# Dealing the maxima products of an attention stage over its score slots by weighted places, at most three to a place

**Profiler page.** The page is one execution under the profiler, slowest core; times in us unless marked ns, Lnnn a source line. Parts: engine busy times, 40 slices in busy tenths (PEclk is TensorE's granted clock), DMA queues, the critical chain, the costliest instruction groups (busy, mean ns, idle before and its releaser), DMA issues.

```text
span 770.8 us, 9718 instructions
## 1 busy us (share of the span) xinstructions
PE 740.6 (96%) x3570; PEld 513.1 (67%) x3570; DVE 451.4 (59%) x1017; ACT 360.7 (47%) x606; POOL 265.7 (34%) x215
## 2 busy tenths in 40 slices
PE   6999998999999999999998899999999999999996
PEld 4468887888888788788876455555555454343884
DVE  5667875421211424611668898777887888234685
ACT  3545655433343433332320555555565666887122
POOL 2665556654358565433500301012100103021233
PEclk9999999999999999999999999999999999999998
DMA  8902001252322232220593870001000000000011
GB/s 331 371 28 97 1 1 41 110 185 82 108 95 85 82 123 82 82 83 0 87 150 46 104 106 3 1 2 54 3 1 1 2 1 1 15 0 1 1 55 55
DMA packets 15988, 51.55 MB, mean 67 GB/s; under 512 B 2435, under 2 KB 3331, under 8 KB 14534
## 3 DMA queue, kind: packets, MB, share of 16 engines
q1 hardware_dynamic: 15942, 50.95, 23.8%
HBM read 41.11 MB, written 2.10 MB: 56 GB/s over the span
## 4 chain that ended last, share of the span: by engine, by line
PE 82%; DVE 8%; POOL 3%; DMA 3%; issue 2%; ACT 1%; SPq 0%; POOLq 0%; DVEq 0%
PE psum L1335 10%; PE psum L1337 9%; PE psum L1336 9%; PE psum L1582 8%; PE psum L1495 8%; PE psum L1594 8%; PE psum L1366 7%; PE psum L1368 7%; PE psum L1367 7%; PE psum L1340 4%; DMA qt<-ql 3%; DVE psum L797 2%; POOL wo_raw L1217 2%; PE psum L1585 2%; DVE rowmax L801 2%
## 5 line engine op out<-in xcount | busy, mean ns | idle before, releaser
L1156 ACT ACTIVATE probs<-psum 128x512 f32<-128x512 f32 x288 | 160.9, 603 | 90.6 <-PE psum L1582 58.5
L1175 POOL TENSOR_TENSOR rstd<-ve,mhalf 128x1 f32<-128x1 f32 x64 | 37.1, 579 | 324.8 <-DVE ve L623 316.1
L1495 PE MATMUL psum<-kt,qt 112*128 112x512 f32 (+3 forms) x384 | 129.8, 395 | 3.6 <-DMA qt<-ql 1.5
L801 DVE TENSOR_REDUCE rowmax<-psum 128x1 f32<-128x512 f32 (+2 forms) x176 | 113.7, 685 | 23.0 <-PE psum L1495 11.0
L1210 POOL TENSOR_TENSOR wf_lo<-wf_raw,wf_hi 128x1536 fp32r<-128x1536 f32 x28 | 98.1, 3504 | 74.4 <-ACT wf_hi L949 74.3
L1582 PE MATMUL psum<-qt,kt 112*128 112x512 f32 x288 | 120.0, 439 | 2.1 <-DVE mt_lo L774 1.6
L1582 PEld LDWEIGHTS psum<-qt,kt 112*128 112x128 f32 x288 | 53.2, 189 | 62.2 <-ACT probs L1156 50.0
L695 DVE TENSOR_TENSOR hid<-silu,psum 128x512 f32<-128x512 f32 x28 | 19.2, 687 | 127.3 <-PE psum L1368 116.3
L1495 PEld LDWEIGHTS psum<-kt,qt 112*128 112x128 f32 x384 | 70.4, 193 | 29.9 <-DVE rowmax L797 10.3
L797 DVE CUSTOM_DVE_ANT_0 psum<-psum,late 128x512 f32<-128x512 f32 (+1 forms) x128 | 77.5, 647 | 18.2 <-PE psum L1495 17.3
L1366 PE MATMUL psum<-mt_hi,wf_hi 128*128 128x512 f32 x224 | 87.6, 391 | 0.3 <-PE psum L1337 0.3
(11 more groups left out here) (158 smaller groups left out, 1302.7 us busy)
## 6 DMA issues: line engine op xcount, KB each, us to landing
wf_raw<-in_wf SPq DMA_DIRECT2D x28, 768.0 KB, 4.4
wo_raw<-in_wo SPq DMA_DIRECT2D x9, 1024.0 KB, 12.5
x<-in_x SPq DMA_DIRECT2D x8, 256.0 KB, 8.1
wq_raw<-in_wq SPq DMA_DIRECT2D x8, 256.0 KB, 4.7
qt<-qh SPq DMA_DIRECT2D x8, 256.0 KB, 11.7
qt<-mt_hi SPq DMA_DIRECT2D x8, 256.0 KB, 11.9
out<-x SPq DMA_DIRECT2D x8, 256.0 KB, 2.0
we_raw<-in_we SPq DMA_DIRECT2D x4, 382.0 KB, 7.0
```

The source lines that it names most:

```text
L801: dve.tensor_reduce(rowmax[:, b, part, q, j:j + nh], s1_bank(use)[:, 0:nh * kw].rearrange("p (h k) -> p h k", h=nh), X, ALU.max)\
L1156: act.activation(probs[:, use % P_BUFS, :], s2_bank(use), ACT.Exp).then_inc(p_ready, 1)
L1495: ins = pe.matmul(dst[:, i * kw:(i + 1) * kw], qt[0:STK, j + i, cols(t)], kt[:, q, k0:k0 + kw], start=(i == 0), stop=not diagonal, skip_gr ...
```

**Timings so far.**

| | before |
|---|---|
| time, median of 3 runs | 770.21 us (769.7 to 770.87) |
| the profiled execution's own time | 773.18 us |
| its span in the trace | 770.8 us |
| PE busy | 740.6 us (96%) |
| PEld (weight loads, beside PE) | 513.1 us (67%) |
| DVE (VectorE) busy | 451.4 us (59%) |
| ACT (ScalarE) busy | 360.7 us (47%) |
| POOL (GpSimd) busy | 265.7 us (34%) |
| chain that ended last | PE 82%, DVE 8%, POOL 3%, DMA 3% |

**Computes.**

```python
    B, S, H = hidden_states.shape           # 1, 1024, 512
    qkv = hidden_states @ Wqkv
    q = qkv[..., :nH * d].reshape(B, S, nH, d)
    k = qkv[..., nH * d:nH * d + d]
    v = qkv[..., nH * d + d:]
    scores = jnp.einsum('bqhd,bkd->bhqk', q, k) * scale
    alibi = slopes[:, None, None] * (pos_k - pos_q).astype(jnp.float32)
    scores = jnp.where(causal[None, None], scores + alibi[None], NEG_INF)
    probs = jax.nn.softmax(scores, axis=-1)
    attn = jnp.einsum('bhqk,bkd->bqhd', probs, v).reshape(B, S, H)
    return attn @ Wo
...
    x = x + _layernorm(_L1_attn_ref(_layernorm(x, axis=-1), L1_attn_Wqkv, L1_attn_Wo), axis=-1)
    x = x + _layernorm(_L1_ffn_ref(_layernorm(x, axis=-1), ...), axis=-1)
```

**Patch.** Before, the number of maxima products for a place was the same everywhere within a stretch: those still due for the most pressing tile, divided by the places left. Now each place has a weight (`gap`): 0.5, plus 1.2 for the place ahead of a value batch (the third of a slot), plus 0.45 or 0.7 for the place ahead of a turn or a projection step. A place gets products by its weight, at most three (`S1_BUFS`). The order and the number of the products stay. The list `sums` says which value batches stand in a slot; with `PAIRED_FROM = NT`, `paired` is true for no tile, so each slot still holds the one batch of the slot before.

```diff
+PAIRED_FROM = NT
...
+def paired(t):
+
+    return PAIRED_FROM <= t < NT - 1
...
-    slots = [[t, kb, p, None, None, None] for t in range(NT) for p in range(2) for kb in range(t + 1)]
+    slots = [[t, kb, p, None, None, None, []] for t in range(NT) for p in range(2) for kb in range(t + 1)]
...
+    waiting = []
+    for n in range(scores):
+        t, kb, p = slots[n][0:3]
+        waiting.append((n, t, kb, p))
+        if kb == t or not paired(t) or kb % 2:
+            slots[n + 1][6] += waiting
+            waiting = []
...
-    for n in range(4 * (start[NT - 1] - LEAD)):
-        even = max((due[t] - done) / (4 * (start[t] - LEAD) - n) for t in range(2, NT) if 4 * (start[t] - LEAD) > n)
-        credit += even
-        take = min(int(credit + 1e-6), len(left))
...
+    gap = [0.5] * (4 * scores)
+    for n in range(scores):
+        gap[4 * n + 2] += 1.2 * len(slots[n][6])
+        for place, steps in enumerate(slots[n][4]):
+            for t, step in steps:
+                if step[:-1] in ("turn", "project") and 4 * n + place:
+                    gap[4 * n + place - 1] += 0.45 if step[:-1] == "turn" else 0.7
+    left = row_maxima_order()[len(sum(early_maxima_order(), [])):]
+    due = [left.index((t, len(score_pieces(t)))) + 1 if t >= 2 else 0 for t in range(NT)]
+    done, credit = 0, 0.0
+    for n in range(4 * (start[NT - 1] - LEAD)):
+        even = max((due[t] - done) / sum(gap[n:4 * (start[t] - LEAD)]) for t in range(2, NT) if 4 * (start[t] - LEAD) > n)
+        credit += even * gap[n]
+        take = min(int(credit + 1e-6), S1_BUFS, len(left))
...
-                    if g == 3 and before is not None:
-                        values(*before)
+                    if g == 3:
+                        for summed in sums:
+                            values(*summed)
```

More of the change, by code:

```diff
@@ L164, in row_maxima_order @@
     return order
+def paired(t):
+    return PAIRED_FROM <= t < NT - 1
 def attention_slots():
-    slots = [[t, kb, p, None, None, None] for t in range(NT) for p in range(2) for kb in range(t + 1)]
+    slots = [[t, kb, p, None, None, None, []] for t in range(NT) for p in range(2) for kb in range(t + 1)]
     scores = len(slots)
     for e in range(2 * (NT + 2)):
-        slots.append([None, None, None, None, None, e])
+        slots.append([None, None, None, None, None, e, []])
     for slot in slots:
@@ L185, in attention_slots @@
         slot[4] = [[] for g in range(5)]
-    start = [t * (t + 1) for t in range(NT)]
-    left = row_maxima_order()[len(sum(early_maxima_order(), [])):]
-    due = [left.index((t, len(score_pieces(t)))) + 1 if t >= 2 else 0 for t in range(NT)]
-    done, credit = 0, 0.0
-    for n in range(4 * (start[NT - 1] - LEAD)):
-        even = max((due[t] - done) / (4 * (start[t] - LEAD) - n) for t in range(2, NT) if 4 * (start[t] - LEAD) > n)
-        credit += even
-        take = min(int(credit + 1e-6), len(left))
[L196 to L201, removed]
+    waiting = []
[5 more added lines that the diff above has]
+            waiting = []
+    start = [t * (t + 1) for t in range(NT)]
     enter, busy, at = [], set(), 0
@@ L237, in attention_slots @@
             slots[turn3[t] + after][4][place].append((t, step))
+    gap = [0.5] * (4 * scores)
[12 more added lines that the diff above has]
+        take = min(int(credit + 1e-6), S1_BUFS, len(left))
+        credit -= take
+        slots[n // 4][3][n % 4] = left[:take]
+        left = left[take:]
+        done += take
+    for last in left:
+        slots[start[NT - 1] - LEAD][3][0].append(last)
     assert turn3[NT - 1] + 1 < scores + 2 * (NT - 1)
@@ L932, in experts @@
                            .then_inc(x_ready[3], 1)
-            for t, kb, p, after, steps_back, e in slots:
+            for t, kb, p, after, steps_back, e, sums in slots:
                 for g in range(4):
@@ L1671, in _ @@
             batch = 0
-            before = None
-            for t, kb, p, after, steps_back, e in slots:
+            for t, kb, p, after, steps_back, e, sums in slots:
                 if kb == 0 and p == 0:
@@ L1684, in _ @@
                         s1_item(*item)
-                before = (batch, t, kb, p) if t is not None else None
                 batch += t is not None
```

**Outcome.** About level: a run takes 0.49% more time than it did.

| | before | after |
|---|---|---|
| time, median of 8 runs | 769.75 us (768.17 to 770.87) | 773.72 us (770.69 to 776.04) |
| ratio, 95% interval | | 1.0049 (1.0027 to 1.0070) |
| the profiled execution's own time | 773.18 us | 775.86 us |
| its span | 770.8 us | 772.9 us |
| PE / DVE / ACT busy | 740.6 / 451.4 / 360.7 us | 741.2 / 457.2 / 357.9 us |

The kernel became 0.5% slower.

What follows compares the result with a forecast made beforehand. TensorE was taken to bound the kernel where the change acts, with VectorE close behind. Winning back a third of 13 us of bank waits gave 770.2 - 4.4 = 765.8 us, range 761.0 to 770.5 us.

Steps and rivals of the forecast that it cites:

- puts two or three ahead of the value batch: In each slot, maxima products go ahead of the value batch, whose 1.4 us, with the score product behind, need no VectorE.
- the estimated 13 us of waits for a maxima bank: TensorE's idle time ahead of weight loads over the stage of about 220 us; a third was expected back, 4.4 us.
- The way named for a slower end: Second and third product ahead of the batch find banks unread: 0.1 us in each of 53 slots, 775.5 us; slower: 0.15.

**Why the prediction was wrong.**

The forecast was 765.8 us, 4.4 us under the kernel before; the changed kernel took 773.72 us, 4.0 us over it.

**What made the kernel slower: an item for which the forecast had no term.** One of the 274 items dealt did it: the transpose of the last tile's maxima. The new weights put it, as the third item of its place, ahead of a value batch that was ready, and it waits for VectorE: 2.27 us, where it had waited 0.97 us behind that batch. Moved back behind the batch, with the rest of the change left in, it gives 771.01 us beside 770.57 us for the kernel before (ratio 1.0009, 0.9995 to 1.0023); moved ahead of the batch in the kernel before, with nothing else changed, it gives 773.45 us (1.0047, 1.0028 to 1.0065), against 1.0049 for the whole change. In the traces the cost is about 3.1 us: 1.4 us of longer wait, and 1.7 us because the granted clock is at half for 3.41 us behind it. What the change lost beyond that is within the noise of these runs. The forecast's sum has nothing for this: it took all that is put ahead of a batch for products, which wait for a bank and no more.

The Trainium skill bears on this in "TensorE: Matmul & The Clock Gate", section "Step-by-step: what each phase is for": TensorE can pull weight loads forward, while the matmuls themselves stay in program order. The trace agrees on the order: the batch's matmuls start 0.2 us after the transpose's start, at 655.10 us, though their inputs were there. Their weight loads weren't pulled forward here; they start at 655.10 us too.

**The step that failed: "puts two or three ahead of the value batch".** The change weights the place ahead of a value batch with 1.2, and the forecast gave this a win of 4.4 us, a third of the estimated 13 us of waits for a maxima bank, since VectorE needs nothing from the 1.4 us of the batch and the product behind it. It is the other way round. TensorE has to issue all three before it reaches the batch, 0.23 us apart, and with three banks the third starts only when VectorE, at 0.69 us each and with other steps between, has read the one three before. With this weight alone, and those for turns and projection steps at 0, the kernel was 10.3 us slower than before (780.90 us, ratio 1.0130), with waits of up to 1.11 us for the third product, and moving just the third of each three behind its batch brought it to 771.51 us. The batch covers VectorE's backlog only if TensorE gets to it without waiting, and three in a row make it wait.

**The other term that was missing: the weights for turns and projection steps.** The forecast gave them no number. Alone, with the weight for the value batch at 0, they made the kernel 5.8 us faster (764.73 us, ratio 0.9918, 0.9891 to 0.9946), and the waits of the maxima products' weight loads for VectorE fell from 17.1 to 7.3 us over 425 to 660 us. They move maxima products out of the plain slots, where VectorE couldn't follow, into the slots with 12 projection matmuls, that is, by an estimate from the 0.24 us between their starts, about 12 x 0.24 = 2.9 us of TensorE's time in which VectorE can catch up. That this is why they win is read from the traces and not tested by itself. So the waits were there to be won (17.1 us where the forecast put 13 us); it named the wrong part of the change for them.

**How the two meet.** Without the transpose the changed kernel is at the time of the kernel before (1.0009). The effects of the parts don't add up (10.3 - 5.8 = 4.5 us): with both weights only 13 slots have three ahead of the batch, and not 35. Nor was a wait less a gain in time: from the 7th to the 51st value batch of the changed kernel the idle time ahead of the maxima products' weight loads was 4.4 us less than before, and the stretch took 186.2 us for 186.1 us. Idle time ahead of the score products grew by 3.2 us, mostly for ScalarE, since products moved ahead of the batches leave score products standing directly behind one another, and ahead of the earlier transposes by 2.0 us; that these two ate the gain is read from the traces and not tested. Why both weights together still stand 5 us above the step weights alone, even with no three ahead of a batch (770.08 us for 764.73 us), is open; over that same stretch the traces show 4.8 us more of the maxima products' waits for VectorE in the former.

**The way named for a slower end.** That the second and third product ahead of the batch find their banks unread and hold up the values was the forecast's rival: it named the mechanism, at 0.1 us in each of 53 slots, 775.5 us. The weight for the value batch alone shows it, at 9.4 us over 35 slots. That the changed kernel came within 2 us of 775.5 us is luck: there nearly all of the loss came from one slot, since a transpose waits for more than a bank: for the last two maxima and four more VectorE steps, 2.27 us at once.

**What can be seen in the trace of before.** The transpose's wait of 0.97 us stood in its waits, with VectorE's chain behind it, and the dealing says which item comes last: with no maxima product after it, nothing but the batch can cover that chain. Working out where the new weights put this item would have shown the wait. The half clock behind it could be feared but not counted on: the trace of before has it right behind a standstill of 2.37 us that ends at 126.2 us.

**What to carry to other kernels.**

Ahead of work that is ready, put only what can be issued without waiting; what depends on a slow consumer belongs behind it; here filling all three buffers at once was already one too many. Where producer and consumer run at different speeds, deal the producer's items by the time that other work gives the consumer, that is into the slots that are long for another reason. When a change puts several weights in at once, price each alone: here one won 5.8 us, one lost 10.3 us, and the visible result was neither.

**What the runs showed of the hardware.**

A TensorE wait of 2.27 us in the changed kernel and one of 2.40 us in the kernel before with the transpose ahead were each followed by 3.41 us of half clock, beginning 0.9 us and 0.1 us behind the transpose's start; waits of 0.83 and 0.97 us at the same place were not. So such a wait cost more than twice its excess: 1.4 us more of waiting, 3.1 us in all. The mean granted clock of all runs fits this: 0.990 in the changed kernel and 0.990 in the kernel before with the transpose ahead, for 0.993 with the transpose moved back and 0.992 before, where one such stretch is worth 0.002. But half clock need not follow: all eight traces have the same standstill of 2.37 us of TensorE that ends between 124 and 128 us, and 3.41 us of half clock begin within 1.1 us of its end in five of them and not in the other three.

Another 3.41 us at half clock comes and goes at the beginning of the attention, whatever the dealing: it began at 413.7 us in the trace of before and at 427.1 us in that of the changed kernel, stood near 426 us in two of the variants, and in four others there was none between 400 and 440 us. At 1.7 us each, that is, by estimate, a good part of the scatter between single runs (768.3 to 773.0 us over 23 runs of the kernel before), and a difference of 2 us between two traces at one point of the program says little before the granted clock of both has been looked at.
